# Where a node product of the third message layer is made: second attention or output pass

### What does this kernel compute?

```python
h = jnp.maximum(_layernorm(x, axis=-1), 0.0)       # x: after the second attention
# L3, per node
aggr_msg = jax.ops.segment_sum(msg_j, row, num_segments=N)
out = x @ W_c.T + b_c + aggr_msg                   # x here is h; x @ W_c.T is the centre product
return ssp(out) @ W_o.T + b_o                      # ssp(v) = softplus(v) - log 2
# then: x = x + L3(h)
```

### What does the change do?

1. The second attention no longer multiplies by W_c. It turns all six tiles of normed rows over into a tile of two PSUM banks, copies them with one ScalarE instruction, and stores them transposed as `h3_T` (384 KB a chunk), where it stored the product before.
2. The feed-forward writes the bias row b_c, spread over 128 partitions once, into every row of `sum3`, as 262 stores of 192 KB on SyncE's queue.
3. The output pass loads `sum3`, `h3_T` and `x3`. TensorE turns the sums over into PSUM and adds W_c times `h3_T` there; ScalarE's absolute value and VectorE's softplus end read that PSUM tile, so the result is already transposed for the product with W_o, and the copy between is gone.

```diff
@@ feed_forward_spans
+                def start_sum(n, s, turn):
+                    chunk = turn * (SLOTS // 2) + s // 2
+                    sp.dma_start(span_of(accumulator, chunk)[:, s % 2 * THIRD:(s % 2 + 1) * THIRD], start_row[:, :]).then_inc(started, 16)
+
+                sp.wait_ge(start_set, 1)
+                walk(sp, tiles, [(0, load), (5, store), (6, start_sum)])
...
+                nc.vector.tensor_copy(start_row[:, :], down[0][:, 0:THIRD]).then_inc(start_set, 1)
...
+                nc.tensor.matmul(down[0][:, 0:THIRD], k["ones"][:, :], k["bias_rows"][:, 1024:1024 + THIRD], start=True, stop=True).then_inc(spread, 1)
@@ attention2_spans
-                def multiply_half(h, s):
-                    nc.tensor.matmul(product[:, 0:THIRD], k["ones"][:, :], k["bias_rows"][:, 1024:1024 + THIRD], start=True, stop=False,
-                                     skip_group_check=True)
-                    for r in range(3):
-                        last = nc.tensor.matmul(product[:, r * D:(r + 1) * D], normed_T[:, s % 2, h, r * P:(r + 1) * P], k["W"]["l3_c"],
-                                                start=False, stop=True, skip_group_check=True)
-                    last.then_inc(multiplied[h], 1)
...
+                    for r in range(TILES):
+                        last = nc.tensor.transpose(turned[:, r // 3, r % 3 * D:(r % 3 + 1) * D], normed[:, s, r, :], k["identity"][:, :])
+                    last.then_inc(transposed, 1)
...
-                                    (6, turn_low),
-                                    (7, multiply_low),
-                                    (6, turn_high),
-                                    (0, lambda n, s, turn: edges_project(ed, nc, pe, k, w_kv, w_q, k["bias_rows"], n)),
-                                    (7, multiply_high)])
+                                    (6, turn_normed),
+                                    (0, lambda n, s, turn: edges_project(ed, nc, pe, k, w_kv, w_q, k["bias_rows"], n))])
...
-                    nc.scalar.activation(flat(made[:, s, 0:3, :]), product[:, 0:THIRD], ACT.Copy).then_inc(made_ready[0], 1)
...
+                    nc.scalar.activation(normed_T[:, s, :, :], halves(turned), ACT.Copy).then_inc(copied, 1)
...
+                    act.dma_start(column_chunk(out_T, n), normed_T[:, s, :, :].rearrange("p b w -> p (b w)")).then_inc(turned_stored[s], 16)
@@ output_spans
-                        sp.wait_ge(finished, n - SLOTS + 1)
+                        sp.wait_ge(totalled, n - SLOTS + 1)
                     sp.dma_start(flat(acc[:, s, :, :]), span_of(accumulator, n)).then_inc(loaded[s], 16)
-                    sp.dma_start(flat(xs[:, s, :, :]), span_of(x, n)).then_inc(loaded[s], 16)
+                    sp.dma_start(normed[:, s, :], column_chunk(normed_T, n)).then_inc(loaded[s], 16)
...
+                    sp.dma_start(flat(xs[:, s, :, :]), span_of(x, n)).then_inc(x_loaded[s], 16)
...
-                walk(sp, n_chunks, [(0, load), (5, store)])
+                walk(sp, n_chunks, [(0, load), (1, load_x), (6, store)])
...
+                def add_up(n, s, turn):
+                    pe.wait_ge(loaded[s], (turn + 1) * 32)
...
+                    for r in range(TILES):
+                        nc.tensor.matmul(total[s % 2][:, r // 3, r % 3 * D:(r % 3 + 1) * D], acc[:, s, r, :], k["identity"][:, :],
+                                         is_transpose=True, start=r % 3 == 0, stop=False, skip_group_check=True)
+                    for h in range(2):
+                        last = nc.tensor.matmul(total[s % 2][:, h, 0:THIRD], k["W"]["l3_c"], normed[:, s, h * THIRD:(h + 1) * THIRD],
+                                                start=False, stop=True, skip_group_check=True)
+                    last.then_inc(totalled, 1)
...
-                walk(pe, n_chunks, [(2, multiply), (1, turn_over)])
+                walk(pe, n_chunks, [(3, multiply), (0, add_up)])
...
-                walk(act, n_chunks, [(2, copy), (0, tails)])
+                walk(act, n_chunks, [(0, size), (0, decay), (0, tail)])
```

More of the change, by code:

```diff
@@ L3062, in _, with feed_forward_spans @@
                 bn_finish_scalar(bn, nc, act)
-def feed_forward_spans(nc, k, y_T, z_T, n_chunks, valid):
+def feed_forward_spans(nc, k, y_T, z_T, accumulator, n_chunks, valid):
     tiles = 2 * n_chunks
@@ L3073, in feed_forward_spans @@
         z = sbuf("z", [P, SLOTS, THIRD])
+        start_row = sbuf("start_row", [P, THIRD])
         up = [psum(f"up{s}", [P, 2, 512]) for s in range(2)]
@@ L3079, in feed_forward_spans @@
             sem(x) for x in ("normed_ready", "raised", "hidden_ready", "lowered", "z_ready", "eps_set"))
+        spread, start_set, started = (sem(x) for x in ("spread", "start_set", "started"))
         bn = bn_state(sbuf, psum, sem, tiles - 1)
@@ L3098, in store @@
                     sp.dma_start(half_of(z_T, s % 2, turn * (SLOTS // 2) + s // 2), z[:, s, :]).then_inc(stored[s], 16)
-                walk(sp, tiles, [(0, load), (5, store)])
+                def start_sum(n, s, turn):
[3 more added lines that the diff above has]
+                walk(sp, tiles, [(0, load), (5, store), (6, start_sum)])
                 for s in range(SLOTS):
                     sp.wait_ge(stored[s], 16 * uses(tiles, s))
+                sp.wait_ge(started, 16 * tiles)
             @block.vector
@@ L3106, in _ @@
                 nc.vector.memset(bn["eps"][:, :], BN_EPS).then_inc(eps_set, 1)
+                dve.wait_ge(spread, 1)
+                nc.vector.tensor_copy(start_row[:, :], down[0][:, 0:THIRD]).then_inc(start_set, 1)
                 def norm(n, s, turn):
@@ L3265, in _, with attention2_spans @@
                                      (1, lambda n, s, turn: ln_var(ln, nc, dve, n, s))])
-def attention2_spans(nc, k, table, x, out, out_normed, accumulator, n_chunks):
+def attention2_spans(nc, k, table, x, out, out_normed, out_T, n_chunks):
     with phase(nc, "f_l2") as (sbuf, psum, sem):
@@ L3280, in attention2_spans @@
         normed = sbuf("normed", [P, SLOTS, TILES, D])
[L3281 to L3284, removed]
+        normed_T = sbuf("normed_T", [P, SLOTS, 2, THIRD])
+        turned = psum("turned", [P, 2, 512])
         loaded = [sem(f"loaded{s}") for s in range(SLOTS)]
@@ L3287, in attention2_spans @@
         normed_stored = [sem(f"normed_stored{s}") for s in range(SLOTS)]
-        made_stored = [sem(f"made_stored{s}") for s in range(SLOTS)]
+        turned_stored = [sem(f"turned_stored{s}") for s in range(SLOTS)]
         new_ready = sem("new_ready")
-        transposed, copied, multiplied, made_ready = ([sem(f"{x}_{h}") for h in ("low", "high")]
-                                                      for x in ("transposed", "copied", "multiplied", "made_ready"))
+        transposed, copied = (sem(x) for x in ("transposed", "copied"))
         ln = ln_state(sbuf, psum, sem, TILES)
@@ L3314, in _ @@
                     sp.wait_ge(normed_stored[s], 16 * uses(n_chunks, s))
-                    sp.wait_ge(made_stored[s], 16 * uses(n_chunks, s))
+                    sp.wait_ge(turned_stored[s], 16 * uses(n_chunks, s))
             @block.gpsimd
@@ L3360, in _, with turn_normed @@
             def _(pe):
-                def turn_half(h, s):
-                    for r in range(3):
-                        last = nc.tensor.transpose(turned[:, r * D:(r + 1) * D], normed[:, s, 3 * h + r, :], k["identity"][:, :])
-                    last.then_inc(transposed[h], 1)
-                def turn_low(n, s, turn):
+                def turn_normed(n, s, turn):
                     pe.wait_ge(ln["applied"], n + 1)
                     if reused(n, 1):
[L3371 to L3377, removed]
-                def multiply_half(h, s):
-                    nc.tensor.matmul(product[:, 0:THIRD], k["ones"][:, :], k["bias_rows"][:, 1024:1024 + THIRD], start=True, stop=False,
-                                     skip_group_check=True)
-                    for r in range(3):
-                        last = nc.tensor.matmul(product[:, r * D:(r + 1) * D], normed_T[:, s % 2, h, r * P:(r + 1) * P], k["W"]["l3_c"],
-                                                start=False, stop=True, skip_group_check=True)
-                    last.then_inc(multiplied[h], 1)
[L3387 to L3397, removed]
+                        pe.wait_ge(copied, n)
+                    for r in range(TILES):
+                        last = nc.tensor.transpose(turned[:, r // 3, r % 3 * D:(r % 3 + 1) * D], normed[:, s, r, :], k["identity"][:, :])
+                    last.then_inc(transposed, 1)
                 walk(pe, n_chunks, [(0, lambda n, s, turn: edges_turn_src(ed, nc, pe, k, n, s, turn)),
@@ L3414, in norm @@
                     if reused(n, SLOTS):
-                        act.wait_ge(transposed[1], n - SLOTS + 1)
+                        act.wait_ge(transposed, n - SLOTS + 1)
                         act.wait_ge(normed_stored[s], 16 * turn)
@@ L3427, in norm_rest, with copy_turned @@
```

(85 more changed lines are left out.)

13 lines of the change are left out of this document (5 added, 8 removed).

### Where does the old version spend its time?

The page is one execution under the profiler, slowest core; times in us unless marked ns, Lnnn a source line. Parts: engine busy times, 40 slices in busy tenths (PEclk is TensorE's granted clock), DMA queues, the critical chain, the costliest instruction groups (busy, mean ns, idle before and its releaser), DMA issues. The chain is left out here.

```text
span 7941.1 us, 132052 instructions
## 1 busy us (share of the span) xinstructions
PE 5798.8 (73%) x32962; PEld 4406.8 (55%) x32962; DVE 5008.3 (63%) x16748; ACT 4164.3 (52%) x9475; POOL 4127.9 (52%) x3964
## 2 busy tenths in 40 slices
PE   0038887886888888899943388888888666666566
PEld 0027766665777777655532266666666444444465
DVE  5865558997666666666666556666666344444487
ACT  4975555665333333344479845555555333333399
POOL 1027777776777777300000077666663688888500
PEclk7569999998999999999955599999999788888799
DMA  5876669997444444344489955555554344444499
GB/s 154 245 218 208 209 198 304 338 338 258 123 132 132 128 132 132 117 150 151 151 322 389 355 159 182 179 175 175 177 175 150 81 72 70 72 71 70 118 360 333
DMA packets 1008215, 1489.32 MB, mean 188 GB/s; under 512 B 211316, under 2 KB 629688, under 8 KB 1007971
## 3 DMA queue, kind: packets, MB, share of 16 engines
q1 hardware_dynamic: 705602, 868.46, 34.2%
q0 software_dynamic: 170464, 259.07, 14.8%
q10 hardware_dynamic: 132048, 360.64, 11.8%
HBM read 840.59 MB, written 645.11 MB: 187 GB/s over the span
## 5 line engine op out<-in xcount | busy, mean ns | idle before, releaser
L611 POOL DMA_INDIRECT f_l_rows<-f_h,f_l_end x2096 | 2015.1, 961 | 2126.9 <-DMA f_l_end<-kept_idx 1326.6
L611 POOL DMA_INDIRECT f_gcn_rows<-f_table,f_gcn_end x1048 | 1054.2, 1006 | 788.2 <-DMA f_gcn_end<-kept_idx 476.7
L2634 PE MATMUL f_gcn_total<-f_gcn_hot,f_gcn_rows 128*128 128x256 f32 (+1 forms) x2096 | 635.7, 447 | 233.6 <-DMA f_gcn_rows<-f_table,f_gcn_end 125.6
L604 POOL DMA_INDIRECT f_sum<-f_l_edges_sums,f_l_edges_target x392 | 627.1, 1600 | 149.8 <-issue 117.7
L2784 PE MATMUL f_l_sums<-f_l_message,f_l_hot 128*128 128x136 f32 x5240 | 655.6, 281 | 3.2 <-issue 3.2
L2784 PEld LDWEIGHTS f_l_sums<-f_l_message,f_l_hot 128*128 128x128 f32 x5240 | 630.6, 192 | 4.2 <-issue 3.9
L2634 PEld LDWEIGHTS f_gcn_total<-f_gcn_hot,f_gcn_rows 128*128 128x128 f32 x2096 | 380.3, 191 | 441.3 <-DVE f_gcn_hot L2373 109.1
L2583 DVE SCALAR_TENSOR_TENSOR f_gcn_y<-f_gcn_product,kept_dis,const_rows 128x128 f32<-128x128 f32 x1572 | 429.2, 342 | 288.0 <-PE f_gcn_product L2646 286.0
L2764 PE MATMUL f_l_kv<-const_matrices,f_l_rows_T 128*128 128x256 f32 x2096 | 551.6, 397 | 2.1 <-ACT f_l_rows_T L2799 2.1
L2807 ACT ACTIVATE f_l_query<-f_l_q 128x512 f32<-128x512 f32 x262 | 156.4, 597 | 746.4 <-PE f_l_q L2769 739.1
L2660 ACT ACTIVATE f_gcn_acc_T<-f_gcn_total 128x768 f32<-128x768 f32 x262 | 212.3, 810 | 616.4 <-PE f_gcn_total L2634 614.7
(11 more groups left out here) (254 smaller groups left out, 14396.8 us busy)
## 6 DMA issues: line engine op xcount, KB each, us to landing
f_gcn_own<-f_table SPq DMA_DIRECT2D x262, 384.0 KB, 4.3
f_table<-f_norm_out SPq DMA_DIRECT2D x131, 384.0 KB
f_table<-f_gcn_result ACTq DMA_DIRECT2D x131, 384.0 KB, 3.0
f_x<-f_gcn_result ACTq DMA_DIRECT2D x131, 384.0 KB, 4.9
f_h<-f_gcn_normed ACTq DMA_DIRECT2D x131, 384.0 KB, 6.1
f_l_own<-f_h SPq DMA_DIRECT2D x131, 384.0 KB, 3.7
f_y<-f_l_y ACTq DMA_DIRECT2D x131, 384.0 KB
f_ffn_ys<-f_y SPq DMA_DIRECT2D x262, 192.0 KB
```

The lines of the kernel that those rows point to most:

```text
L604: pool.indirect_dma_start(accumulator, bass.IndirectOffsetOnAxis(ap=st["target"][:, s, lane:lane + 1], axis=0), st["sums"][:, s % 2, lane, ...
L611: pool.indirect_dma_start(rows[:, lane, :], None, table, bass.IndirectOffsetOnAxis(ap=numbers[:, lane:lane + 1], axis=0)).then_inc(done, 16)
L2634: last = nc.tensor.matmul(total[s % 2][:, b, low - b * THIRD:high - b * THIRD], rows[:, s, lane, :], hot[:, s % 2, HOT_AT[lane]:HOT_AT[lan ...
```

### How long did it take before?

| | before |
|---|---|
| time, median of 3 | 7947.65 us |
| the profiled execution's own time | 7943.81 us |
| its span | 7941.1 us |
| PE busy | 5798.8 us (73%) |
| DVE busy | 5008.3 us (63%) |
| ACT busy | 4164.3 us (52%) |
| POOL busy | 4127.9 us (52%) |
| mean granted TensorE clock | 0.896 |
| HBM read, written | 840.59 MB, 645.11 MB |

### What happened to the run time?

Change in run time: -1.6%.

The changed kernel takes 7814.92 us (median of four runs) against 7946.9 us: 132 us less. The medians stand at 0.9834 to each other; the ratio worked out over all runs is 0.9841, with a 95% interval of 0.9829 to 0.9853.

A forecast was written before the change was run, and what follows sets the result against it. The prediction took PE as the second attention's bound with GpSimd close behind, PE as the feed-forward's, and transfers as the output pass's; -165 + 3 + 135 = -27 us gave 7920 us, range 7870 to 7985.

The forecast's parts named there:

- What bounds the second attention: Second attention: PE fills the stage, 717 of 800 us; without 2.6 us of matmuls a chunk, GpSimd's gathers stop it near 10.1 us.
- The term of -165 us: Second attention: 11.5 us a chunk falls to about 10.1 on 131 chunks, about 180 us, of which 165 counted.
- The term of +3 us for the feed-forward: Feed-forward: writing 50 MB of start rows costs nothing but some 3 us of start and drain.
- The term of +135 us for the output pass: Output pass: a third load of 384 KB takes 3.26 us a chunk to 4.3, 135 us more on 131 chunks.
- The sum: Whole kernel: -165 + 3 + 135 = -27 us, giving 7920 us.
- The rival that was named: Second attention: PE-ACT waits hold 11 us a chunk, gaining only 65 us; output pass pays 135; kernel 8020 us; slower: chance 0.20.

### Why was the prediction wrong?

The direction held, and so did the outline: the second attention gives, the feed-forward costs nothing, the output pass pays. Both large terms were mis-sized, and the first rested on a wrong cause.

**What bounds the second attention: wrong.** The prediction took PE's work as the bound, since PE was busy 717 of 800 us, and expected the pace to fall because 2.6 us of product matmuls a chunk go, until GpSimd's gathers stop it. The main cause of the gain is another: the copies of the product on ScalarE, with the waits around them. With all product matmuls put back on PE in the changed kernel, and PE busy 797 of 800 us, the stage took 1412.5 us against 1405.1, no difference beyond that of two executions. With one ScalarE copy of that product put back as well, it took 1622.8 us, as much as before the change (1618.4), and the kernel 8033.34 us. From the other side, the kernel before without its two copies of the product and the waits for them, all its matmuls kept, went from 1618.4 to 1479.9 us in that stage. The timelines show how: ScalarE works through its list in order, and a copy that waits for the last matmuls of one chunk holds back the copy that PE needs to begin the next one, so that PE and ScalarE wait for each other in a ring. This way of the delay is read from the timelines; that the copies are the cause is shown by the runs. A PE that reads 90% busy in such a ring isn't the bound.

The Trainium skill, in "Perfetto Trace Analysis", section "Identifying the Most-Contended Engine", says that matmul busy time is not a good measure of how close TensorE is to its limit, because pipelined matmuls look smaller in the trace. The trace agrees that the number misleads: PE read 716 busy us of 800 at a pace of 11.9 us a chunk in the kernel before, and 797 of 800 at the faster pace of 10.4 us with the same product matmuls and no copies of the product. That pipelining is the reason is not shown here.

**The term of -165 us: too small, measured -213.3 us.** Its two ends were both off. The pace before was put at 11.5 us a chunk, from GpSimd's count in a window that began early in the stage, where GpSimd still ran ahead into its six free slots at 77 to 79 gathers in 100 us; later in the stage it made 536 in 800 us, 11.9 us a chunk. The pace after was put at GpSimd's 10.1 us. GpSimd did go at 10.2 us (629 gathers in 800 us), but it did not hold the stage in the profiled execution: PE waited for no gather, and 205 us of 1200 for ScalarE's copies of the turned rows, and the chunks came 10.4 us apart. With one gather fewer a chunk the stage took 1423.3 us, no less. In another execution of the same code of this stage PE did wait 105 us for gathers, and the stage took 1393.6 us, so the two bounds lie close together. From the 1.4 us a chunk that were left between its two ends the prediction also took off 15 us for small waits between PE and ScalarE that would stay; they did stay, and they were in both paces already.

**The term of +3 us for the feed-forward: right.** It measured +0.8 us, with 226 GB/s instead of 150 beside a full PE.

**The term of +135 us for the output pass: too large, measured +84.9 us.** The prediction read a DMA share of 1.05 as a full DMA, took the pace of 3.26 us a chunk as that of the transfers, and added one more transfer at the add stage's price of 1.0 us. But ScalarE was busy 98 of 100 us in that pass, and the four transfers of the changed pass would by the add stage's 388 GB/s have taken 4.05 us a chunk, not 4.3 (an estimate: 4 x 384 KB at 388 GB/s). The pass after the change goes at 396 GB/s, 3.97 us a chunk. That the added load is what costs was right: with it left out, the pass fell from 533.0 to 448.2 us. But the share said nothing on how much room there was. It read 1.04 to 1.07 in four forms of this pass: the kernel before, where ScalarE was busy 98 of 100 us (359 GB/s); the same with one ScalarE instruction fewer (369 GB/s, 11.6 us shorter, no engine full); the changed kernel (396 GB/s); and the changed kernel without the third load, where PE was busy 300 of 300 us (359 GB/s). In the first, by a small margin, and in the last an engine held the pass, not the transfers. The same section of the Trainium skill says that DMA should be judged by HBM utilization and not by occupancy, since 16 engines make occupancy misleading; the trace agrees as to the occupancy, with 359 to 396 GB/s under nearly one and the same share.

**The sum.** 213.3 - 165 leaves 48 us of miss in the attention and 135 - 84.9 leaves 50 us in the output pass, both to the same side. The rival that was named, that waits between PE and ScalarE would hold the stage at 11 us a chunk after the change, had the right engines and the wrong size: they held it at 10.4 us. Its figure was 8020 us, and the kernel with one copy of the product put back ended at 8033 us, but that is chance: in that kernel the attention gave nothing, where the rival had it give 65 us.

### What carries over to other kernels?

Before pricing work taken from an engine that reads 90% busy, look at what the engines in its ring do in order. An instruction that waits in the middle of an in-order stream delays all that stands behind it: here a copy of 0.81 us, with a wait of 1.66 us in front of it, cost 1.6 us a chunk, 210 us in all. Ask whether the engine behind a buffer waits for the one before it, and not only whether the one before it is busy. Read the pace of a stage from a window in which all buffers have filled. Don't read a DMA share of 1.0 as a bound: the same pass showed it whether the transfers, PE or ScalarE held it. An added transfer need not cost its own time either; the third load cost 0.65 us a chunk (84.9 us on 131 chunks), because before it an engine and not the transfers had held the pass.

### What did the runs show of the hardware?

PE waits more in the changed second attention (205 us in 1200, against 124 before), and there the granted clock of TensorE falls for single chunks. Windows of the changed kernel around such a chunk:

```profile
5500.00:5503.00 3.00, 1.31 (x10) 1.07 (x10) 2.69 (x12) 2.18 (x6) 2.39 (x3) 1.00 0.22 66
5503.30:5510.30 7.00, 6.96 (x17) 3.99 (x18) 2.81 (x11) 0.81 (x1) 5.27 (x6) 0.50 0.65 211
5514.00:5521.00 7.00, 6.16 (x38) 4.42 (x37) 5.91 (x22) 3.27 (x7) 5.48 (x6) 1.00 0.66 206
```

In the first 3 us PE was busy 1.31 us; for the next 7 us the granted clock was 0.50, that is 1.2 GHz, and PE did 17 matmuls in the time in which it does 38 at 2.4 GHz. GpSimd issued six gathers in either stretch, and its six slots carried it over the slow chunk. ScalarE's copies that begin a chunk (L2794) start at 5500.38, 5514.13 and 5524.08 us: 13.75 us for the slow chunk, 9.95 us for the next. So in these rows the ring runs at the full clock faster than GpSimd's 10.2 us a chunk, and the slow chunks bring its mean to 10.4 us. From 5100 to 5900 us the granted clock was 0.97, where the kernel before, and the changed kernel with the product matmuls put back, had 1.00; this may be why that much more work on PE cost next to nothing, but no run isolates it. The Trainium skill, in "TensorE: Matmul & The Clock Gate", section "Part 1: The HAM clock gate", says that a gate lets the array's clock through at half or full rate by how busy PE has been recently; these rows are in line with it.
